# Later normalisation of output tiles, split last tiles and reordered projections in an eight-core attention and expert layer

## The diff under test

Output tiles of superblocks 28 to 34 have their statistics read by ScalarE 4 slots after the tile (before: 1), their scale made 6 slots after (2), the rows normalised 8 after (3) and stored 9 after (4). They use five row buffers instead of three; the two new ones are halves of the accumulator that the experts no longer need. Each tile of superblock 35 is split: a unit P multiplies the first seven of eight blocks of Wo inside superblock 35 and VectorE adds that to the residual row; a unit O multiplies only the eighth, straight from the context tile in on-chip memory, after the last step. In superblocks 0 to 2 the key projection of the last chunk moves ahead of the value projections of the last two. Chunks 16 and 17 are projected in superblock 2 instead of 3.

```diff
...
+    PARTS = {"K": 2, "Q": 2, "Q2": 1, "V": 1, "B": 2, "O": 2, "P": 2, "G": 1, "D": 1, "T": 1, "S1": 1, "M": 1}
...
+                pr = pr[:-6] + [x for x in pr[-6:] if x.kind == "K"] + [x for x in pr[-6:] if x.kind == "V"]
+                if s < 2:
+                    longs += even(pr + [Unit("B")] if s == 1 else pr, 0, 0.72)
+                    short += even(self.s1_side(s + 1), 0.8, 0.95)
+                else:
+                    longs += even(pr, 0, 0.6) + even(self.proj(16) + self.proj(17), 0.62, 1.0)
+                    short += even(self.s1_side(s + 1), 0.72, 0.95)
             else:
-                for n in range(16, 22):
-                    f = (n - 16) / 6
-                    longs += even(self.proj(n), f, f + 1 / 6)
-                    if n > 16:
-                        short += even(self.s1_chunk(4, 7 - (n - 17)), f, f + 1 / 6)
+                for n in range(18, 22):
+                    f = (n - 18) / 4
+                    longs += even(self.proj(n), f, f + 0.25)
+                    short += even(self.s1_chunk(4, 7 - (n - 18)), f, f + 0.25)
+                short += even(self.s1_chunk(4, 3), 0.85, 1.0)
...
-                longs += even([Unit("O", s - 1, qt) for qt in range(4)], 0.2, 1.0)
+                longs += even([Unit("O", s - 1, qt) for qt in range(4)], *((0.2, 1.0) if m < 31 else (0.05, 0.45)))
+            if m == 31:
+                longs += even([Unit("P", s, qt) for qt in range(4)], 0.68, 0.98)
...
-        for _ in range(8):
+        for _ in range(6):
             self.slots.append((None, []))
         for qt in range(4):
-            alone([Unit("O", 35, qt)])
-            for _ in range(3):
-                self.slots.append((None, []))
+            self.slots.append((None, [(Unit("O", 35, qt), 0, 1)]))
+            self.slots.append((None, []))
...
+def xi(o):
+    return o % 3 if o < 2 else (o - 2) % 5
...
+    XR = [XN[i][:, :] for i in range(3)] + [ACC[:, 1024 * i:1024 * (i + 1)] for i in range(2)]
...
+        elif x.kind == "O" and x.a == 35:
+            e.wait_ge(s_norm, 4 * 36)
...
+                if (8 * half + k) * parts // 16 != part or (x.kind == "P" and k == 7):
...
+                elif x.kind == "O" and x.a == 35:
+                    if k == 7:
+                        i = e.matmul(aux[:, 512 * half:512 * (half + 1)], CT[(4 * 35 + 3) // 2 % 2][:, 128 * x.b:128 * (x.b + 1)],
+                                     WO[:, k, 512 * half:512 * (half + 1)], start=True, stop=True)
+                elif x.kind == "P":
+                    i = e.matmul(aux[:, 512 * half:512 * (half + 1)],
+                                 HB[:, 512 * k + 128 * x.b:512 * k + 128 * (x.b + 1)],
+                                 WO[:, k, 512 * half:512 * (half + 1)], start=(k == 0), stop=(k == 6))
...
+    def lag_o(x):
+        return (1, 2, 3, 4) if x.a in (3, 35) else (4, 6, 8, 9)
...
-            dev_at.setdefault(x.slot + 1, []).append(x)
-            scale_at.setdefault(x.slot + 2, []).append(x)
-            out_at.setdefault(x.slot + 3, []).append(x)
+            dev_at.setdefault(x.slot + lag_o(x)[0], []).append(x)
+            scale_at.setdefault(x.slot + lag_o(x)[1], []).append(x)
+            out_at.setdefault(x.slot + lag_o(x)[2], []).append(x)
...
+        xn = XR[xi(o)]
+        e.wait_ge(s_u, x.u + 1)
+        if x.a == 35:
+            e.wait_ge(s_pa, x.b + 1)
+        else:
+            e.wait_ge(s_xb, o + 1)
...
+    def dve_part(e, x):
+        o = od.find[("O", 35, x.b, 0, 0)].i
         e.wait_ge(s_u, x.u + 1)
         e.wait_ge(s_xb, o + 1)
...
+        e.tensor_tensor(XR[xi(o)], AUX[x.bank][:, :], XR[xi(o)], ALU.add).then_inc(s_pa, 1)
...
-        return x.slot - 12 if x.i < 5 else max(x.slot - 12, outs[x.i - 3].slot + 5)
+        y = rows_slot(x)
+        return y - 12 if x.i < 7 else max(y - 12, outs[x.i - 5].slot + lag_o(outs[x.i - 5])[3] + 1)
...
+                at(max(x.slot + LAG + 3, od.begin[3] + 1), "q", 5)
...
+                elif x.b == 0 and x.a < 35:
+                    at(od.begin[x.a + 1] + 6, "cx", x)
                 elif x.b == 0:
-                    at(od.begin[x.a + 1] + 6, "cx", x)
+                    at(od.begin[35] + 64 + 12, "cx", x)
                 if x.a >= 4:
-                    at(x.slot + 4, "st", x)
+                    at(x.slot + lag_o(x)[3], "st", x)
...
-                    if o >= 5:
-                        e.wait_ge(s_os[o % 3], 16 * ((o - 2) // 3))
+                    if o >= 7:
+                        e.wait_ge(s_os[xi(o)], 16 * ((o - 2) // 5))
+                    elif o >= 5:
+                        e.wait_ge(s_of, 32)
...
+                    n = 8 if s < 35 else 7
+                    e.dma_start(HB[:, 0:512 * n].rearrange("p (k c) -> p k c", k=n),
+                                ctx_d[qchunk(s), 0:n].rearrange("k p c -> p k c")).then_inc(s_cx, 16)
...
```

More of the change, by code:

```diff
@@ L30 @@
 class Unit:
-    PARTS = {"K": 2, "Q": 2, "Q2": 1, "V": 1, "B": 2, "O": 2, "G": 1, "D": 1, "T": 1, "S1": 1, "M": 1}
+    PARTS = {"K": 2, "Q": 2, "Q2": 1, "V": 1, "B": 2, "O": 2, "P": 2, "G": 1, "D": 1, "T": 1, "S1": 1, "M": 1}
     def __init__(self, kind, a=0, b=0, c=0, d=0):
@@ L138, in build @@
                 pr = [x for n in range(4 * s + 4, 4 * s + 8) for x in self.proj(n)]
-                longs += even(pr + [Unit("B")] if s == 1 else pr, 0, 0.72)
-                short += even(self.s1_side(s + 1), 0.8, 0.95)
-            else:
-                for n in range(16, 22):
-                    f = (n - 16) / 6
-                    longs += even(self.proj(n), f, f + 1 / 6)
-                    if n > 16:
-                        short += even(self.s1_chunk(4, 7 - (n - 17)), f, f + 1 / 6)
+                pr = pr[:-6] + [x for x in pr[-6:] if x.kind == "K"] + [x for x in pr[-6:] if x.kind == "V"]
[5 more added lines that the diff above has]
+                    short += even(self.s1_side(s + 1), 0.72, 0.95)
+            else:
+                for n in range(18, 22):
[3 more added lines that the diff above has]
+                short += even(self.s1_chunk(4, 3), 0.85, 1.0)
             block(s, longs, short, s + 1 if s < 3 else None, s > 0)
@@ L381, in build_program @@
     s_cx = sem("cx_ld")
-    s_xn = [sem(f"xn{i}") for i in range(3)]
-    s_os = [sem(f"os{i}") for i in range(3)]
+    s_xn = [sem(f"xn{i}") for i in range(5)]
+    s_os = [sem(f"os{i}") for i in range(5)]
     s_fw = [sem(f"fw{i}") for i in range(4)]
@@ L394, in build_program @@
     s_zero, s_qz = sem("zero_strips"), sem("zero_rows_q")
+    s_pa = sem("part_added")
     s_oh, s_ln, s_lr = sem("resid"), sem("ln"), sem("ln_scale")
@@ L436, in pe_bank @@
             e.wait_ge(s_oh, y.i + 1)
+        elif y.kind == "P":
+            e.wait_ge(s_pa, y.i + 1)
         elif y.kind == "M":
@@ L503, in pe_waits @@
             e.wait_ge(s_wo, 16)
-        elif x.kind == "O":
+        elif x.kind == "O" and x.a == 35:
+            e.wait_ge(s_norm, 4 * 36)
+        elif x.kind in ("O", "P"):
             e.wait_ge(s_cx, 16 * (x.a - 28 + 2))
@@ L537, in pe_unit @@
             for k in range(8):
-                if (8 * half + k) * parts // 16 != part:
+                if (8 * half + k) * parts // 16 != part or (x.kind == "P" and k == 7):
                     continue
@@ L781, in dve_out @@
         o = x.i
-        xn = XN[o % 3]
+        xn = XR[xi(o)]
         e.wait_ge(s_u, x.u + 1)
-        e.wait_ge(s_xb, o + 1)
-        e.tensor_tensor(xn[:, :], AUX[x.bank][:, :], xn[:, :], ALU.add).then_inc(s_oh, 1)
+        if x.a == 35:
+            e.wait_ge(s_pa, x.b + 1)
+        else:
+            e.wait_ge(s_xb, o + 1)
+        e.tensor_tensor(xn, AUX[x.bank][:, :], xn, ALU.add).then_inc(s_oh, 1)
         e.wait_ge(s_oh, o + 1)
@@ L838, in vector_program @@
                     dve_out(e, x)
+                elif x.kind == "P":
+                    dve_part(e, x)
                 elif x.kind == "B":
@@ L948, in act_out @@
         else:
-            dst = XN[o % 3][:, :]
-        e.activation(dst, XN[o % 3][:, :], AF.Identity, bias=st[:, 15:16], scale=st[:, 14:15]).then_inc(s_on, 1)
+            dst = XR[xi(o)]
+        e.activation(dst, XR[xi(o)], AF.Identity, bias=st[:, 15:16], scale=st[:, 14:15]).then_inc(s_on, 1)
     def scalar_program(e):
@@ L1005, in build_program, with rows_slot @@
     outs = [x for x in od.units if x.kind == "O"]
+    def rows_slot(x):
+        return od.find[("P", 35, x.b, 0, 0)].slot if x.a == 35 else x.slot
     def xn_slot(x):
-        return x.slot - 12 if x.i < 5 else max(x.slot - 12, outs[x.i - 3].slot + 5)
+        y = rows_slot(x)
+        return y - 12 if x.i < 7 else max(y - 12, outs[x.i - 5].slot + lag_o(outs[x.i - 5])[3] + 1)
     def pool_weights(e, wi):
@@ L1021, in pool_bias @@
         o = x.i
-        e.wait_ge(s_xn[o % 3], 16 * (o // 3 + 1))
+        e.wait_ge(s_xn[xi(o)], 16 * sum(1 for y in range(o + 1) if xi(y) == xi(o)))
         if o == 0:
             e.wait_ge(s_bias, 1)
```

(24 more changed lines are left out.)

## The computation

```python
Q, K, V = x @ Wq + bq, x @ Wk + bk, x @ Wv + bv          # x: (8, 4096, 1024) f32
Q, K = _rope_pair(Q, K)                                   # over the whole row, before the heads
scores = einsum('bhqd,bhkd->bhqk', Q, K)                  # 16 heads of 64, causal
ctx = softmax(where(causal, -inf, scores) / 8) @ V
x = _layernorm(x + ctx @ Wo + bo)
x = _layernorm(x + expert_ffn(x))    # result (8, 4096, 1024)
# expert_ffn: 8 experts, each token's top 2; only the first 2048 tokens of batch row 0
# have expert outputs in this kernel's layout: out[0, c:2048:8] comes from core c's out_ffn
```

## Where the time went without the edit

| what | before |
|---|---|
| time, median of 3 runs | 3439.28 us (3435.64 to 3600.33) |
| profiled execution | 3437.69 us, span 3436.1 us, cores 3412.8 to 3436.1 us |
| TensorE (PE) busy | 2642.9 us, 77% |
| VectorE (DVE) busy | 1780.9 us, 52% |
| ScalarE (ACT) busy | 1777.8 us, 52% |
| GpSimd (POOL) busy | 889.2 us, 26% |
| output store, issue to landing | 2.9 us median |
| 200 us from 3000 on | PE 158.75, DVE 137.17, ACT 111.71 us busy |
| 200 us from 3200 on | PE 151.06, DVE 75.44, ACT 125.19 us busy |
| 60 us from 180 on | PE 30.86, POOL 11.58 us busy |
| 60 us from 480 on | PE 46.47, POOL 37.90 us busy |

### Profiler output for the unedited kernel

The page is one execution under the profiler, slowest core; times in us unless marked ns, Lnnn a source line. Parts: engine busy times, 40 slices in busy tenths (PEclk is TensorE's granted clock), DMA queues, the critical chain, the costliest instruction groups (busy, mean ns, idle before and its releaser), DMA issues.

```text
span 3436.1 us, 62209 instructions; the slowest of 8 cores (3412.8 to 3436.1 us)
## 1 busy us (share of the span) xinstructions
PE 2642.9 (77%) x14137; PEld 1276.7 (37%) x14400; DVE 1780.9 (52%) x2000; ACT 1777.8 (52%) x3679; POOL 889.2 (26%) x638
## 2 busy tenths in 40 slices
PE   4667577886888878888888788888877777787875
PEld 2334343333344444443444434344443323333332
DVE  4122244565555545655655455555444666666722
ACT  1223222554555556655565566666655445555574
POOL 0333356284212223132122331321321111000001
PEclk8988899999999999999999999999999899998897
DMA  7755433222222223222222232123212121111112
GB/s 139 135 107 123 112 95 111 77 72 39 57 60 55 56 62 90 61 36 54 59 54 64 52 82 58 38 57 65 55 41 56 65 71 65 56 55 53 39 53 82
DMA packets 101691, 237.31 MB, mean 69 GB/s; under 512 B 13668, under 2 KB 63748, under 8 KB 95364
## 3 DMA queue, kind: packets, MB, share of 16 engines
q0 software_dynamic: 18864, 84.42, 15.0%
q1 hardware_dynamic: 82516, 148.90, 13.5%
HBM read 269.44 MB, written 48.38 MB: 92 GB/s over the span
## 4 chain that ended last, share of the span: by engine, by line
PE 58%; DVE 14%; issue 11%; ACT 6%; DMA 4%; POOL 4%; SPq 1%; DVEq 0%; ACTq 0%; another core or an unknown queue 0%; POOLq 0%
PE AUX L467 12%; PE CTX L610 11%; PE S L591 11%; DVE MX L655 9%; PE AUX L544 8%; PE AUX L549 4%; PE AUX L562 3%; ACT P L922 3%; PE AUX L557 3%; PE AUX L568 2%; DVE CXB L714 1%; POOL XN L1049 1%; DMA KP<-ST 1%; DVE XN L785 1%; POOL ACC L1052 1%
## 5 line engine op out<-in xcount | busy, mean ns | idle before, releaser
L655 DVE TENSOR_REDUCE MX<-AUX 128x2 bf16<-128x1024 f32 (+3 forms) x1200 | 1342.1, 1142 | 881.9 <-PE AUX L467 670.7
L922 ACT ACTIVATE P<-S 128x512 bf16<-128x512 f32 (+9 forms) x2560 | 1258.8, 535 | 664.1 <-PE S L591 344.3
L610 PE MATMUL CTX<-P,VP 128*128 128x512 bf16 (+8 forms) x2452 | 870.4, 358 | 330.1 <-ACT P L922 198.3
L467 PE MATMUL AUX<-KP,QP 128*128 128x512 bf16 (+3 forms) x2333 | 707.2, 375 | 299.0 <-DVE MX L655 109.7
L591 PE MATMUL S<-QP,KP 128*128 128x512 bf16 (+3 forms) x2520 | 894.3, 358 | 22.5 <-ACT P L922 9.7
L610 PEld LDWEIGHTS CTX<-P,VP 128*128 128x128 bf16 x2560 | 253.5, 99 | 692.8 <-issue 514.4
L467 PEld LDWEIGHTS AUX<-KP,QP 128*128 128x128 bf16 x2400 | 189.4, 98 | 669.3 <-issue 623.4
L591 PEld LDWEIGHTS S<-QP,KP 128*128 128x128 bf16 x2560 | 252.9, 99 | 284.8 <-issue 67.9
L702 POOL TENSOR_TENSOR ST<-EO,TAB 128x1024 bf16<-128x1024 bf16 x76 | 161.1, 2119 | 607.4 <-ACT EO L882 606.1
L1025 POOL TENSOR_TENSOR XN<-XN,BIASB 128x1024 f32<-128x1024 f32 x34 | 80.0, 2358 | 731.0 <-DMA XN<-x 722.8
L882 ACT ACTIVATE EO<-AUX,BKQ 128x512 bf16<-128x512 f32 (+1 forms) x168 | 104.7, 674 | 254.6 <-PE AUX L544 254.6
(11 more groups left out here) (97 smaller groups left out, 2065.7 us busy)
## 6 DMA issues: line engine op xcount, KB each, us to landing
XT<-xbf_d SPq DMA_DIRECT2D x38, 1024.0 KB, 5.4
FW<-gu POOLq DMA_DIRECT2D x64, 512.0 KB, 5.4
TAB<-tab SPq DMA_DIRECT2D x48, 384.0 KB, 6.0
FW<-dn POOLq DMA_DIRECT2D x32, 512.0 KB, 5.3
XN<-x SPq DMA_DIRECT2D x32, 512.0 KB, 4.5
out<-XN SPq DMA_DIRECT2D x32, 512.0 KB, 2.9
KP<-ST SPq DMA_DIRECT2D x192, 64.0 KB, 2.0
QP<-q_d SPq DMA_DIRECT2D x32, 260.0 KB
```

The source lines that it names most:

```text
L467: i = e.matmul(aux[:, 512 * hh:512 * hh + cols], qp[:, qbuf(s), h, 128 * qt:128 * (qt + 1)], kp[:, n % NSLOT, h, 0:cols], start=True, stop ...
L610: e.matmul(CTX[:, c0:nq], vp[:, n % NSLOT, kt % 4, VO[h]:VO[h] + 128], P[t % 3][:, c0:nq], start=first, stop=last).then_inc(s_pv, 1)
L655: e.tensor_reduce(mx[:, m, 2 * p:2 * p + 2, qt, c], aux[:, :].rearrange("p (b n) -> p b n", b=2)[:, :, 0:cols], axis=AX.X, op=ALU.max).the ...
L922: e.activation(P[t % 3][:, c0:nq], S2[t % 3][:, c0:nq], AF.Exp, scale=0.125).then_inc(s_exp, 1)
```

## On the chip

The kernel now needs 2.5% less time.

The changed kernel takes 3350.36 us (median of 4, 3345.93 to 3356.69). Its ratio to the kernel before is 0.9748, with a 95% interval of 0.9718 to 0.9778: 2.5% faster.

A forecast was written before the change was run, and what follows sets the result against it. TensorE was taken to set the pace, losing time where its in-order partners are held. Savings of 40 + 35 + 11 = 86 us, less something for new VectorE waits, gave 3360 us, range 3315 to 3405.

The forecast's parts named there:

- 40 us at the output tiles: Output tiles: four slots of lag and three score buffers save 40 of TensorE's 65 us waiting for exponentials.
- 35 in the side stage: Side stage: moved key units and chunks 16 and 17 save some 35 of 49 us of key-chunk and query waits.
- 11 at the end: End: 21 us less after the last context matmul, about 10 us more inside the last superblock, net 11.
- The reason given first: Output tiles: ScalarE asks for statistics one slot after the tile, stands about 5 us each, and stops the exponentials behind.
- 40 of the 65 us of waits: Output tiles: of TensorE's 64.9 us waiting for exponentials, 40 go; small ScalarE operations and the 1.2 us normalisation stay.
- the rival that the forecast named: Output tiles: ScalarE waits only turn into waits for VectorE's row maxima and two result banks; with other losses, about 3445 us.
- 9 us in two places, the chunks fill the third: Side stage: key unit moves ahead about 9 us in two places; chunks 16 and 17 fill the third, query wait goes.
- the trip through memory vanishes, the moved matmuls cost 10: End: context's memory trip and a buffer wait vanish, 21 us less; 56 moved matmuls cost about 10 us in last superblock.
- the last row's wait for a buffer: End: this wait vanishes together with the context's trip through memory, 21 us less for both.

## Afterwards

### Why the prediction was right, and where its steps were not

The forecast was 3360 us as a sum of three savings: 40 us at the output tiles, 35 in the side stage (superblocks 0 to 3, with most of the projections), 11 at the end. The kernel took 3350.36 us, and cut at the superblock starts the three came to 41, 35 and 13. So the places and sizes were right. The reason given first, at the output tiles, was right too; in the side stage and at the end the sizes came out partly by luck.

**Main cause: output tiles read too soon.** ScalarE used to ask for a tile's statistics one slot after the tile, stood 134.4 us over 27 tiles, and held the exponentials behind it. With the old lags alone put back into the changed kernel, superblocks 28 to 34 take 615.7 us, as much as the 616.3 of before, against 574.9 with the later lags, and the kernel takes 3406.4 us. Since that version keeps all five row buffers, the later lags are the whole cause there. With the later lags but three buffers (and whole last tiles) those superblocks stay at 576.9 us. The four times that were moved (statistics, scale, rows, store) were put back together, not one by one; the trace points to the statistics, for which ScalarE waited 112.5 us in these superblocks before, against 3.4 us before the normalisations. The Trainium skill's page "TensorE: Matmul & The Clock Gate", in its section on the architecture of the array, says that ScalarE and VectorE take their instructions strictly in order; the trace agrees, an exponential starting 1.2 us after the statistics that ScalarE had waited 3.23 us for.

**The step "40 of the 65 us of waits".** The size held, by another account. The wait for exponentials between the starts of superblocks 28 and 35 fell by 42 us (47.7 to 5.4), so nearly all of it went. But 17 us came back as waits for VectorE's row maxima (9.1 to 26.1), the rival that the forecast named. What made up for it was left out of the forecast: TensorE's clock. Over these superblocks TensorE's busy time for the same matmuls fell by 23.7 us (477.8 to 454.1), its idle time by 20.3.
**The step "9 us in two places, the chunks fill the third".** The forecast was that a key unit (the projection of one chunk's keys) moved ahead of two value units saves about 9 us in each of superblocks 0 and 1, and that the projections of chunks 16 and 17 fill the gap in superblock 2. Superblock 0 gave 18 us and superblock 1 only 4: the waits for key chunks there had been 19.2 and 3.9 us. With the key order alone put back, they lost 14.1 and 0.9 us again. In superblocks 2 and 3 the forecast counted both moves as if they were independent. Together they saved 13 us there; the two chunks alone would have saved 25.6 (289.3 to 263.7, with the old key order), the key unit alone 8.5 (with the chunks put back). Over the whole side stage either move alone did nearly as well as both: from 494.0 us before to 464.8 with the key units alone (chunks put back), 461.4 with the chunks alone (key units put back), and 458.9 with both. So it is luck that the sum of 35 came out: its parts were 18, 4 and 13 instead of 9, 9 and some 17.

The token chunks have two buffers, and the load of a chunk waits for the last value unit of the chunk two before. A key unit pulled ahead needs its chunk one unit after the key unit before it, while its load has just been issued; in superblock 2 TensorE waited 11.2 us for it. The value units that it passed come later, so the buffer for chunk 16 comes free later, and that chunk is needed right behind them. Its load, issued 1.5 us after the first of three weight loads, landed after 13.9 us and held TensorE 16.2 us. With a third wait of 3.3 us these make 30.7. With the key unit left in place in superblock 2 only, that load was issued 5.8 us before the weight loads and landed after 5.0 us, and the kernel took 3336 to 3340 us, faster than the change itself. That the weight loads slowed the load is read from these times; no run moved them alone.

**The step "the trip through memory vanishes, the moved matmuls cost 10".** Against the kernel before both sizes came out: the end went from 46.3 to 24.9 us, the last superblock from 105.9 to 116.8. But other parts of the change are in these numbers, and the split that the net gain of 11 us was put down to gains nothing. With whole last tiles the kernel took 3351.94 us, and the last superblock with the end 137.1 us against 138.1: the moved matmuls cost 16 us in the last superblock and save 16 us at the end. The forecast did count the last row's wait for a buffer, but failed to ask what five buffers alone would do. Taking two of them away from the version with whole tiles costs 6.7 us (143.8 instead of 137.1), a store, a load and a bias addition in the chain again. The other 6.9 us, from 150.7 before to 143.8, came in the last superblock, where the tiles of superblock 34 run (105.9 to 95.9 us up to the last context matmul, while the end grew from 44.8 to 47.7); the old lags put back alone cost 7.5 us in this stretch. So 6.9 and 6.7 us, less 1.0 for the split, make the 12.6 us gained there. The closer slots of the last tiles were not tried alone.

What stays open: how much of the shorter waits and how much of the clock would remain if either were changed alone. No run here holds the clock fixed.

### What to carry to other kernels

An engine that works in order should come to a result only when it is ready. A late read holds a buffer longer, and here three were enough for it outside the end (576.9 us against 574.3 with five); an early one stops everything behind it, and here TensorE's clock fell with it. Before moving work off an end, ask whether it lands on a stretch that is as tight, and what the cheaper part of the change would do by itself. Two moves that each fill a gap do not add up when they shorten the lead of the same load, here one by starting it later and one by needing it sooner.

### What the runs showed of the hardware

After a wait of 2.70 us TensorE's granted clock fell: in the 6 us window around it the clock was 0.85, in the next 0.87, although TensorE was busy 5.15 us there; after the change all windows around the same tile were at 1.00. Over superblocks 28 to 34 TensorE's busy time for the same matmuls fell by 23.7 us while the granted clock rose, as much as its idle time (20.3 us).

The same 1 MB load of a token chunk landed after 4.7 to 16.1 us, the median being 5.6, as the line of that load in the changed kernel shows:

```profile
DMA to landing us min/median/max: 4.7/5.6/16.1
```

In this trace and in three others (the kernel before, the key units put back, the key unit moved in superblocks 0 and 1 only) the slowest of the 38 loads, at 16.1, 14.9, 20.5 and 22.0 us, was issued within 4 us of three weight loads. A lead sized by the median fails at such a place: the load that took 13.9 us held TensorE 16.2 us.
